# Each head's upper and lower plane of probabilities transposed by a transfer of its own

### What is the reference?

```python
q = rmsnorm((layernorm(x) @ Wq).reshape(B, Sq, H, D), gq)
k = rmsnorm((ctx @ Wk).reshape(B, Skv, H, D), gk)
v = (ctx @ Wv).reshape(B, Skv, H, D)
attn = softmax(einsum("bqhd,bkhd->bhqk", q, k) / sqrt(D))
x = x + einsum("bhqk,bkhd->bqhd", attn, v).reshape(B, Sq, H * D) @ Wo
h = square(relu(layernorm(x) @ ternary(W_fc).T))
x = x + rms_norm(h) @ ternary(W_proj).T
```

### Which lines change?

The one transposing transfer of each head becomes two of four tiles: the upper plane's is issued after that plane's semaphore, the lower plane's after its own. Each has landing semaphores of its own, and `attend` waits for both. Both halves of a buffer are also freed apart: the upper plane of a later step waits for the upper landing alone, the lower for the lower landing, which VectorE now waits for itself. The bytes, tiles and matmuls are the same. The written-out lists of the first four and last five steps are reordered on all five engines; the core of that is shown for SyncE. `t_scale` has one more wait, for the scale of the chunk before.

```diff
-        def land_p(n, u):
+        def land_p(n, u, part):
             if n >= PAIRS and n % 2:
-                return pt2_land[u], 16 * ((n - PAIRS) // 2 + 1)
+                return (ph2_land, pl2_land)[part][u], 16 * ((n - PAIRS) // 2 + 1)
...
-            def turn_p(n, u):
-                sp.wait_ge(lo_done[u], n + 1)
+            def turn_p(n, u, part):
+                sp.wait_ge((hi_done, lo_done)[part][u], n + 1)
                 if n >= 2:
                     sp.wait_ge(av_done[u], n - 1)
-                sp.dma_start_transpose(T16[n % 2][u][:, :, :], place_p(n, u)).then_inc(land_p(n, u)[0], 16)
+                half = slice(part * KT * QT, (part + 1) * KT * QT)
+                sp.dma_start_transpose(T16[n % 2][u][:, half, :],
+                                       place_p(n, u)[:, part * KT * QT * P:(part + 1) * KT * QT * P]).then_inc(
+                                           land_p(n, u, part)[0], 16)
...
-            load_k(3)
             load_x(1)
             turn_q(0)
+            load_k(3)
+            load_wo(1)
             load_q(4)
-            load_wo(1)
+            turn_q(1)
             load_k(5)
-            turn_q(1)
             load_q(5)
             load_k(4)
+            load_q(6)
+            turn_p(0, 0, 0)
+            turn_p(0, 0, 1)
+            turn_p(0, 1, 0)
             turn_q(2)
-            load_q(6)
-            turn_p(0, 0)
-            turn_p(0, 1)
+            turn_p(0, 1, 1)
...
                 if i + 2 < STEPS:
                     turn_q(i + 2)
-                turn_p(i, 0)
-                turn_p(i, 1)
+                turn_p(i, 0, 0)
+                turn_p(i, 0, 1)
+                turn_p(i, 1, 0)
+                turn_p(i, 1, 1)
...
             def split_p_hi(n):
                 gp.wait_ge(rec_done[1], n + 1)
-                wait_place(gp, n, 1)
+                wait_place(gp, n, 1, 0)
...
-                pe.wait_ge(*land_p(n, u))
+                pe.wait_ge(*land_p(n, u, 0))
+                pe.wait_ge(*land_p(n, u, 1))
...
             def p_lo(n):
                 dve.wait_ge(hi_done[0], n + 1)
+                wait_place(dve, n, 0, 1)
...
             def split_p_lo(n):
                 dve.wait_ge(sc_done, n + 1)
                 dve.wait_ge(hi_done[1], n + 1)
+                wait_place(dve, n, 1, 1)
...
                 dve.wait_ge(t_wb, c + 1)
+                if c >= 1:
+                    dve.wait_ge(t_scr, c)
```

More of the change, by code:

```diff
@@ L286, in xattn_ffn @@
         lo_done = [sem("lo_done0"), sem("lo_done1")]
-        pt_land = [sem("pt_land0"), sem("pt_land1")]
-        pt2_land = [sem("pt2_land0"), sem("pt2_land1")]
+        ph_land = [sem("ph_land0"), sem("ph_land1")]
+        ph2_land = [sem("ph2_land0"), sem("ph2_land1")]
+        pl_land = [sem("pl_land0"), sem("pl_land1")]
+        pl2_land = [sem("pl2_land0"), sem("pl2_land1")]
         av_done = [sem("av_done0"), sem("av_done1")]
@@ L366, in wait_wkl, with wait_place @@
                 eng.wait_ge(wkl2_done, n - 1)
-        def land_p(n, u):
+        def land_p(n, u, part):
             if n >= PAIRS and n % 2:
-                return pt2_land[u], 16 * ((n - PAIRS) // 2 + 1)
+                return (ph2_land, pl2_land)[part][u], 16 * ((n - PAIRS) // 2 + 1)
             if n >= PAIRS:
-                return pt_land[u], 16 * (PAIRS + (n - PAIRS) // 2 + 1)
-            return pt_land[u], 16 * (n + 1)
-        def wait_place(eng, n, u):
+                return (ph_land, pl_land)[part][u], 16 * (PAIRS + (n - PAIRS) // 2 + 1)
+            return (ph_land, pl_land)[part][u], 16 * (n + 1)
+        def wait_place(eng, n, u, part):
             if n == PAIRS + 1:
@@ L378, in wait_place @@
             elif n > PAIRS:
-                eng.wait_ge(*land_p(n - 2, u))
+                eng.wait_ge(*land_p(n - 2, u, part))
             elif n >= 1:
-                eng.wait_ge(*land_p(n - 1, u))
+                eng.wait_ge(*land_p(n - 1, u, part))
         def wait_wql(eng, n):
@@ L477, in _ @@
             load_q(3)
-            load_k(3)
             load_x(1)
             turn_q(0)
+            load_k(3)
+            load_wo(1)
             load_q(4)
-            load_wo(1)
+            turn_q(1)
             load_k(5)
-            turn_q(1)
             load_q(5)
             load_k(4)
+            load_q(6)
+            turn_p(0, 0, 0)
+            turn_p(0, 0, 1)
+            turn_p(0, 1, 0)
             turn_q(2)
-            load_q(6)
-            turn_p(0, 0)
-            turn_p(0, 1)
+            turn_p(0, 1, 1)
+            load_ffn(0)
+            turn_q(3)
             load_k(6)
-            turn_q(3)
+            turn_p(1, 0, 0)
             load_q(7)
-            turn_p(1, 0)
-            turn_p(1, 1)
-            load_ffn(0)
+            turn_p(1, 0, 1)
+            turn_p(1, 1, 0)
+            turn_p(1, 1, 1)
             load_k(7)
             turn_q(4)
-            turn_p(2, 0)
-            turn_p(2, 1)
+            turn_p(2, 0, 0)
+            turn_p(2, 0, 1)
+            load_ffn(1)
+            turn_p(2, 1, 0)
+            turn_p(2, 1, 1)
             turn_q(5)
-            turn_p(3, 0)
-            turn_p(3, 1)
-            load_ffn(1)
+            turn_p(3, 0, 0)
+            turn_p(3, 0, 1)
+            turn_p(3, 1, 0)
+            turn_p(3, 1, 1)
             for i in range(HEAD, STEPS - 1):
@@ L509, in _ @@
                     turn_q(i + 2)
-                turn_p(i, 0)
-                turn_p(i, 1)
+                turn_p(i, 0, 0)
+                turn_p(i, 0, 1)
+                turn_p(i, 1, 0)
+                turn_p(i, 1, 1)
                 if i == 26:
                     turn_w(1)
-            turn_p(31, 0)
-            turn_p(31, 1)
+            turn_p(31, 0, 0)
+            turn_p(31, 0, 1)
+            turn_p(31, 1, 0)
+            turn_p(31, 1, 1)
             store(0)
@@ L658, in _ @@
             ln_rstd(1, 0)
+            split_q_lo(0)
             split_k_hi(1)
-            split_q_lo(0)
+            gain_root()
+            split_k_lo(1)
+            key_norms(0)
+            query_norms(0)
+            split_q_hi(2)
             split_k_hi(2)
[L662 to L665, removed]
+            split_q_lo(2)
             key_norms(1)
-            split_q_hi(2)
-            split_q_lo(2)
             split_q_hi(3)
+            query_norms(1)
+            ctx_scaled(0)
+            key_norms(2)
             split_k_hi(3)
-            query_norms(1)
+            norm_p(0)
             split_q_hi(4)
-            key_norms(2)
             query_norms(2)
-            ctx_scaled(0)
-            norm_p(0)
             split_p_hi(0)
+            split_k_hi(4)
+            ctx_low(0)
             split_q_hi(5)
             query_norms(3)
-            split_k_hi(4)
             key_norms(3)
-            ctx_low(0)
             split_k_hi(5)
+            ln_rstd(2, 1)
             norm_p(1)
             split_p_hi(1)
+            query_norms(4)
+            key_norms(4)
             split_q_hi(6)
-            key_norms(4)
-            query_norms(4)
-            split_q_hi(7)
             split_k_hi(6)
             norm_p(2)
+            split_q_hi(7)
             split_p_hi(2)
+            query_norms(5)
             key_norms(5)
-            query_norms(5)
-            ln_rstd(2, 1)
+            split_k_hi(7)
             norm_p(3)
+            query_norms(6)
             split_p_hi(3)
-            split_k_hi(7)
-            query_norms(6)
             key_norms(6)
@@ L719, in _ @@
             key_norms(30)
+            w2_home(0)
+            w2_home(1)
             norm_p(28)
-            w2_home(0)
             split_p_hi(28)
+            query_norms(31)
             key_norms(31)
-            query_norms(31)
             norm_p(29)
+            w2_home(2)
             split_p_hi(29)
-            w2_home(1)
+            w2_home(3)
             norm_p(30)
-            w2_home(2)
-            w2_home(3)
             split_p_hi(30)
+            gather(0)
             norm_p(31)
-            gather(0)
             gather(1)
@@ L738, in _ @@
             gather(4)
+            ln_rstd(8, 3)
             gather(5)
-            ln_rstd(8, 3)
             gather(6)
@@ L747, in _ @@
             gather(12)
+            rsqrt_f(0)
             gather(13)
-            rsqrt_f(0)
             rsqrt_f(1)
@@ L828, in p_hi @@
                 act.wait_ge(pn_done, n + 1)
-                wait_place(act, n, 0)
+                wait_place(act, n, 0, 0)
                 act.activation(planes(n, 0, 0), tiles_p(0), ACT.Copy).then_inc(hi_done[0], 1)
@@ L903, in _ @@
             load_gains()
-            table()
             split_q_hi(0)
             ctx_hi(0, bS[0][:, 0:KT * P])
+            table()
             x_hi(1)
+            ctx_hi(1, bS[1][:, :])
             square_k(0)
             wv_copy(0)
-            ctx_hi(1, bS[1][:, :])
             square_q(0)
             ctx_hi(2, bS[0][:, KT * P:2 * KT * P])
-            square_k(1)
-            q_hi(0)
             wv_copy(1)
             k_hi(0)
```

(350 more changed lines are left out.)

### Where does the old version spend its time?

One profiled execution on the slowest core, in us unless ns is written; L12 is line 12 of the kernel. 1 busy time (PEld: TensorE's weight loads), 2 busy tenths in 40 slices (PEclk: granted clock), 3 DMA queues, 4 the chain that ended last, 5 costly groups with the idle time before them and its releaser, 6 DMA issues.

```text
span 298.8 us, 7732 instructions
## 1 busy us (share of the span) xinstructions
PE 275.0 (92%) x2185; PEld 247.5 (83%) x2185; DVE 268.4 (90%) x711; ACT 262.3 (88%) x1133; POOL 225.3 (75%) x356
## 2 busy tenths in 40 slices
PE   6898688999999899999998999999989989899994
PEld 6887577999888788888987988889878877789984
DVE  3788799999999999999999999999997999977884
ACT  2598989999999899999998999999988998973761
POOL 4686787767888778899887888888998766554662
PEclk9999999999999999999999999999999999999999
DMA  6999669697665576766769767566555966520004
GB/s 192 340 208 252 142 114 250 135 237 121 106 113 97 99 110 116 120 103 126 106 123 144 141 93 136 86 130 108 105 101 112 179 109 120 91 40 1 0 3 140
DMA packets 116075, 37.74 MB, mean 126 GB/s; under 512 B 106304, under 2 KB 115520, under 8 KB 116032
## 3 DMA queue, kind: packets, MB, share of 16 engines
q1 hardware_dynamic: 115744, 37.24, 63.0%
q10 hardware_dynamic: 288, 0.00, 0.1%
HBM read 9.96 MB, written 1.05 MB: 37 GB/s over the span
## 4 chain that ended last, share of the span: by engine, by line
DVE 21%; POOL 21%; PE 17%; DMA 15%; issue 12%; ACT 10%; SPq 2%; POOLq 0%; ACTq 0%; DVEq 0%
DMA T<-Wqr 5%; DVE Q L1497 4%; DMA TQ<-Q 4%; POOL rr L623 4%; POOL Pr L560 3%; DMA Wkr<-in_L_xattn_Wk 3%; POOL rr L635 3%; DVE nb L1509 3%; PE bS L1247 3%; POOL Pq L568 2%; DVE kn L1489 2%; DMA T<-Pq 2%; ACT Pr L823 2%; POOL wbig L608 2%; POOL Wor L610 1%
## 5 line engine op out<-in xcount | busy, mean ns | idle before, releaser
L823 ACT ACTIVATE Pr<-bS,nb 128x256 f32<-128x256 f32 x128 | 68.9, 624 | 0.1
L1509 DVE TENSOR_REDUCE nb<-bS 128x2 f32<-128x512 f32 x64 | 43.2, 677 | 0.9 <-PE bS L1065 0.8
L823 ACT ACTIVATION_READ_ACCUMULATOR Pr<-bS,nb 128x1 f32 x128 | 44.0, 357 | 0.0
L1063 PE MATMUL bO<-T,ch 128*128 128x256 f16 x128 | 35.0, 273 | 8.7 <-DVE Ol L1473 6.3
L1063 PE MATMUL bY<-WWh,Oh 128*128 128x256 f32 x128 | 39.3, 307 | 0.2 <-DVE Ol L1473 0.2
L635 POOL TENSOR_TENSOR rr<-sse,mhalf 128x4 f32<-128x4 f32 x32 | 37.4, 1169 | 2.7
L785 ACT ACTIVATE sqj<-bB 128x128 bf16<-128x128 f32 x128 | 37.4, 404 | 1.0 <-PE bB L1065 0.9
L836 ACT ACTIVATE Oh<-bO 128x256 fp32r<-128x256 f32 x64 | 33.3, 521 | 5.6 <-PE bO L1065 5.1
L560 POOL TENSOR_SCALAR Pr<-Pr,rs 128x256 f32<-128x256 f32 x64 | 31.7, 495 | 8.7 <-DVE rs L1516 3.9
L1063 PE MATMUL bS<-kh,TQ 128*128 128x256 f16 x128 | 35.1, 274 | 1.8 <-DMA TQ<-Q 1.6
L623 POOL TENSOR_TENSOR rr<-sse,mhalf 128x4 f32<-128x4 f32 x32 | 34.2, 1068 | 2.7
(11 more groups left out here) (230 smaller groups left out, 1129.9 us busy)
## 6 DMA issues: line engine op xcount, KB each, us to landing
Wqr<-in_L_xattn_Wq SPq DMA_DIRECT2D x8, 256.0 KB, 4.0
Wor<-in_L_xattn_Wo SPq DMA_DIRECT2D x2, 1024.0 KB, 7.7
Wkr<-in_L_xattn_Wk SPq DMA_DIRECT2D x8, 128.0 KB, 4.2
Wvr<-in_L_xattn_Wv SPq DMA_DIRECT2D x2, 512.0 KB, 6.9
WvT<-in_L_ffn_W_fc SPq DMA_DIRECT2D x1, 1024.0 KB, 6.3
Wor<-in_L_ffn_W_proj SPq DMA_DIRECT2D x1, 1024.0 KB, 5.4
out<-xn SPq DMA_DIRECT2D x4, 256.0 KB, 2.2
xt<-in_x SPq DMA_DIRECT2D x1, 768.0 KB, 7.6
```

Source lines behind the costliest of these rows:

```text
L823: last = act.activation(Pr[u][:, t, :], bS[u][:, t * SKV:(t + 1) * SKV], ACT.Exp, bias=nb[u][:, t:t + 1], scale=1.0, accum_out=su[u][:, t: ...
L1063: pe.matmul(dst, sth, mvh, start=start, stop=False, **kw)
L1509: dve.tensor_reduce(nb[u][:, :], bS[u][:, :].rearrange("p (t k) -> p t k", t=QT), AX.X, ALU.max, negate=True).then_inc(nb_done[u], 1)
```

### How long did it take before?

| what | value |
|---|---|
| median of 3 executions | 299.96 us (298.65 to 302.64) |
| profiled execution | 300.61 us, span 298.8 us |
| TensorE matmul busy | 275.0 us, 92% of the span |
| VectorE / ScalarE / GpSimd busy | 268.4 / 262.3 / 225.3 us |
| TensorE busy from 80 to 120 us, 120 to 160, 160 to 200, 200 to 240 | 37.76, 38.78, 37.65, 37.83 us |
| TensorE busy from 0 to 40 us | 32.06 us |
| granted TensorE clock | 1.0 |
| q1 queue (all loads, stores and transposes) | 63.0% of 16 DMA engines' span |
| chain that ended last | DVE 21%, POOL 21%, PE 17%, DMA 15%, issue 12%, ACT 10% |
| of it, DMA into the transposed probabilities | T<-Wqr 5%, T<-Pq 2% |
| GpSimd idle from 30 to 80 us until T<-Pq landed | 2.6 us, 3 times |

### What was expected?

The prediction took TensorE to bound the middle of the kernel, busy 37.65 to 38.78 us in each 40 us. It summed 300.0 - 3 (waits removed) + 1 (added waits and DMA cost) to 298 us, range 292.5 to 304 us.

### Did it help?

Slower: a run takes 2.6% more time than it did.

The changed kernel took 309.47 us (median of 4, 307.05 to 312.54) beside 300.96 us for the kernel before. The ratio is 1.0257, 95% interval 1.0203 to 1.0311: slower, and outside the forecast range of 292.5 to 304 us. (One of the four executions, 312.54 us, fell in a slower state of the chip, and the ratio leaves it out.) The profiled execution took 307.05 us, its span is 305.2 us.

What follows compares the result with a forecast made beforehand.

Steps and rivals of the forecast that it cites:

- the size of one issue: SyncE's issue of a transpose: goes by tiles, 1.23 us for eight, 2.77 us for sixteen, so about 0.6 us for four.
- SyncE's load: SyncE's issue time per step: stays near 3.7 us of some 7.2 us after the split.
- The way to the other side: Four tiles still cost 1.23 us, SyncE needs 6.15 us a step, queries late, about 308 us; slower by over 2%: 0.13.
- tenths of a us per step: Loss if SyncE's issues stay at 1.23 us: a few tenths of a us per step, giving about 308 us.
- the forecast 2.2 to 2.5 us: Landing of a four-tile transpose, estimated from 1.4 us plus 0.2 us a tile.
- the 2 us allowed for them: Reordered lists at the start and the end: can give or take 2 us.
- The forecast gain of 3 us: Waits for landings removed: about 1 to 2 us in the middle and 1 to 2 us at the start.

### Why was the prediction wrong?

**The main cause.** SyncE, which issues all transfers in one fixed order, ran out of issue time. A transposing DMA costs it 1.22 us of issue with four tiles and 1.24 us with eight. Three of them a step are 3.7 us. Five are 6.1 us, or about 6.5 us with the gaps between them, of a step that takes 7.4 us in the kernel before (steps 8 and 29 started 156.0 us apart). Its time waiting for data from 80 to 240 us fell from 58.7 to 4.6 us. Splitting the transfers in the old order cost 9.4 us (309.99 against 300.6 us), and adding two one-tile transposes of a constant per step to the old kernel, with its planes and waits untouched, cost 12.5 us. With one of the two heads split, four issues a step, the loss was 1.0 us (300.79 against 299.83 us).

**The step that failed: the size of one issue.** The prediction read 1.23 us for eight tiles and 2.77 us for sixteen, concluded that issuing goes by tiles, and put four tiles at 0.6 us. So SyncE's load was to stay near 3.7 us a step, and the sum held nothing for it. Four tiles measured 1.22 us, and the split alone cost 9.4 us. The two durations were no measure of size. The 2.77 us issue stood right behind two others whose sixteen tiles had not landed. Over all eight traces the same sixteen-tile transpose took 1.38 or 1.39 us five times with four tiles ahead of it not landed, 1.59 to 1.86 us seven times with eight, and 2.18 to 3.00 us four times with sixteen. The minimum of each size is the number to take: 1.12 us for one tile, 1.19 for four, 1.23 for eight, 1.38 for sixteen. From the old kernel's trace the reading was already to be doubted, since issues of the same eight tiles took between 1.23 and 2.56 us in it.

Those long eight-tile issues have another mark. In the kernel before, from 80 to 240 us, ten took 1.70 to 2.56 us. They began up to 1.8 us after the issue before them had ended, with eight tiles not landed, and 44 others with as many not landed took under 1.5 us. At each of the ten, and nowhere else in that stretch, a transfer of the instruction queue (q8) started, between 0.3 us ahead of the issue's start and 0.8 us behind it. Whether it lengthens the issue was not tested.

**The way to the other side was the right one.** The prediction named it and gave it little weight: four tiles costing 1.23 us, SyncE needing 6.15 us of a step, the queries' transposes late, 308 us. The result is 309.47 us. Its chance of a slowdown, 0.13, was too small for a term that rested on one pair of durations.

**Where the loss falls.** For that way the prediction expected tenths of a us per step. The traces show lumps instead: no loss in eleven plain steps from 8 to 19, where five issues just fit, and jumps where something else stands in the same queue or steps follow faster (steps 29 and 30 started 5.6 us apart in the kernel before, less than five issues take). The traced execution of the changed kernel lost 5.2 us between steps 5 and 8, among the weight loads, 1.3 us at step 20 and 1.5 us at step 30, behind the sixteen-tile transposes. Splitting in steps 8 to 26 only cost 4.6 us and showed jumps at the same two places, the second among whole transfers, behind a landing of the queries of 5.3 us.

**What held.** Four tiles land in 2.5 us, at the top of the forecast 2.2 to 2.5 us. The matmul work is unchanged (275.0 us busy). The reordered lists gave 1 to 1.5 us when run with whole transfers (ratio 0.9965, interval 0.9936 to 0.9995), within the 2 us allowed for them. The forecast gain of 3 us, from landings that end sooner, did not show: with head 1 alone split, where SyncE still waits 30.4 us for data from 80 to 240 us, the kernel was 1.0 us slower, not faster.

**A tempting wrong cause.** The trace of the changed kernel shows a stop of TensorE of 3 us followed by 4 us at a granted clock of 0.55 to 0.60, behind a transpose that took 6.1 us to land, issued after a 1 MB load that had been moved forward. Moving that load back removed both and left the ratio at 1.0251 instead of 1.0257. Keeping the load forward with whole transfers cost nothing. The stop was one form of the loss, not its source.

The Trainium skill, page "DMA: Bandwidth & Descriptors", section "Issuing engines are not separate DMA queues", says that issuing from several engines saves only the time to initiate a DMA, "which is usually small relative to the DMA itself". Here it is not small: 1.22 us of issue against 2.5 us from issue to landing for four tiles, and that issue time decided the result.

What stays open: what SyncE does in the 1.2 us. It is not only a wait for earlier transfers: from 80 to 240 us of the kernel before, eight eight-tile issues began when all of these had landed, and each took 1.23 us. A four-tile issue of the changed kernel that began with nothing ahead of it (at 63.8 us) took 1.19 us. The spare transposes also raised the queue's share of the DMA engines from 63.0% to 66.1%, so they aren't a pure issue cost; the changed kernel's share was 61.0% and that of the split alone 58.4%, both lower than before, and they lost all the same. Issuing part of the transposes from another engine was not tried.

### What carries over to other kernels?

Before a transfer is split, count the issues of the queue that carries it, per step, and take each at the shortest duration that the trace shows for its kind, not scaled by bytes, and add the gap behind it (0.1 us here). If the sum with the additions comes near the step's length, the queue loses its slack, and everything behind it in order, here the queries, comes late, though the split data lands sooner. A few more issues may cost little (the fourth of a step cost 1.0 us over the whole kernel here), and the next one much.

### What did the runs show of the hardware?

A transposing DMA's issue is nearly the same at any size tried: at least 1.12 us for one tile, 1.19 for four, 1.23 for eight and 1.38 for sixteen. From issue to landing the medians were 2.4 us for one tile, 2.5 us for four, 3.0 to 3.4 us for eight and 4.4 to 4.8 us for sixteen. A recorded issue of 2 us or more is not a mark of size: one-tile, four-tile and eight-tile issues of that length were all seen, up to 2.09, 2.43 and 3.34 us. A sixteen-tile issue took longer the more tiles ahead of it had not landed (1.38 us with four, 2.18 to 3.00 us with sixteen), and the long eight-tile issues in the middle of the kernel before each came with a transfer of the instruction queue.
